# Attention products in pairs, context transpositions in twos, a reordered front and tail in a latent cross-attention kernel

**Profile.** How to read it: one execution, slowest core, us unless ns; L and a number is a source line. 1 busy time by engine, 2 the same in 40 slices (tenths; PEclk the granted TensorE clock), 3 DMA queues, 4 the chain that set the end, 5 groups by cost and what they waited for, 6 DMA issues and landing times.

```text
span 345.0 us, 7433 instructions
## 1 busy us (share of the span) xinstructions
PE 333.9 (97%) x2580; PEld 266.2 (77%) x2580; DVE 256.7 (74%) x452; ACT 250.6 (73%) x1164; POOL 50.9 (15%) x61
## 2 busy tenths in 40 slices
PE   7989899999999999999999999999999999889996
PEld 7878678888888888888887788688788888636555
DVE  2898879985998699869876784478655755647993
ACT  3456299887889688879887598687899898935300
POOL 8003011111111111111111021111111111202000
DMA  7998931396439644993496549473634344840001
GB/s 255 293 273 207 206 79 38 96 202 147 101 88 201 150 98 104 196 269 93 105 202 205 162 128 219 101 275 78 210 96 101 91 102 112 251 175 1 2 0 61
DMA packets 43287, 49.78 MB, mean 144 GB/s; under 512 B 5097, under 2 KB 24817, under 8 KB 43121
## 3 DMA queue, kind: packets, MB, share of 16 engines
q1 hardware_dynamic: 43232, 49.30, 56.3%
q10 hardware_dynamic: 16, 0.00, 0.0%
HBM read 23.60 MB, written 0.52 MB: 70 GB/s over the span
## 4 chain that ended last, share of the span: by engine, by line
PE 89%; DVE 5%; ACT 4%; issue 1%; POOL 0%; POOLq 0%
PE score L829 14%; PE att L836 9%; PE proj L758 8%; PE proj L760 8%; PE proj L759 8%; PE proj L768 8%; PE proj L770 8%; PE proj L769 8%; ACT ex L689 2%; PE score L803 2%; PE score L776 2%; PE att L776 1%; DVE q0S L1224 1%; PE proj L993 1%; PE score L1011 1%
## 5 line engine op out<-in xcount | busy, mean ns | idle before, releaser
L689 ACT ACTIVATE ex<-score,negmax 128x128 f32<-128x128 f32 x512 | 181.4, 392 | 42.6 <-DVE negmax L1384 42.0
L689 ACT ACTIVATION_READ_ACCUMULATOR ex<-score,negmax 128x1 f32 x512 | 117.8, 230 | 0.0
L1384 DVE TENSOR_REDUCE negmax<-score 128x4 f32<-128x512 f32 x128 | 86.1, 680 | 30.1 <-PE score L829 30.1
L491 POOL TENSOR_TENSOR vn<-v,rsums 128x512 f32<-128x512 f32 x31 | 33.9, 1094 | 221.6 <-DVE rsums L1392 221.6
L768 PE MATMUL proj<-wkv_hi,ctxT_hi 128*128 128x512 f32 (+1 forms) x144 | 53.5, 371 | 1.5 <-DVE v L1192 1.5
L770 PE MATMUL proj<-wkv_hi,ctxT_lo 128*128 128x512 f32 (+1 forms) x144 | 53.2, 369 | 0.0
L769 PE MATMUL proj<-wkv_lo,ctxT_hi 128*128 128x512 f32 (+1 forms) x144 | 53.1, 369 | 0.0
L760 PE MATMUL proj<-ctxT_hi,wkv_lo 128*128 128x512 f32 x120 | 47.5, 396 | 0.0
L758 PE MATMUL proj<-ctxT_hi,wkv_hi 128*128 128x512 f32 x120 | 47.5, 396 | 0.0
L759 PE MATMUL proj<-ctxT_lo,wkv_hi 128*128 128x512 f32 x120 | 47.5, 396 | 0.0
L829 PE MATMUL score<-q1S,kS 128*128 128x256 f32 x192 | 35.3, 303 | 0.0
(11 more groups left out here) (255 smaller groups left out, 423.4 us busy)
## 6 DMA issues: line engine op xcount, KB each, us to landing
kS<-k_hi SPq DMA_DIRECT2D x120, 64.0 KB, 2.1
kS<-k_hi SPq DMA_DIRECT2D x60, 128.0 KB, 2.4
kS<-k_lo SPq DMA_DIRECT2D x58, 128.0 KB, 2.3
raw<-in_ctx SPq DMA_DIRECT2D x28, 256.0 KB, 5.0
raw<-in_ctx SPq DMA_DIRECT2D x1, 1024.0 KB, 5.0
ex<-in_L_xattn_Wkv SPq DMA_DIRECT2D x2, 512.0 KB, 7.2
v<-in_L_xattn_Wq SPq DMA_DIRECT2D x1, 1024.0 KB, 10.2
ex<-in_L_xattn_Wkv SPq DMA_DIRECT2D x1, 1024.0 KB, 11.9
```

What stands on the lines that cost most here:

```text
L491: nc.gpsimd.tensor_tensor(vn[:, q % 2].rearrange("p t (j d) -> p t j d", j=HG), v[:, u % 2, :, m * P:(m + 1) * P].rearrange("p t (j d) -> ...
L689: ins = nc.scalar.activation(ex[:, q % 2, t, j], score[t][:, j * TQ:(j + 1) * TQ], ACT.Exp, bias=negmax[:, t, j:j + 1], accum_out=sums[:, ...
L1384: nc.vector.tensor_reduce(negmax[:, t], score[t][:].rearrange("p (j q) -> p j q", j=HG), AX.X, ALU.max, negate=True).then_inc(maxed, 1)
```

**Starting point.**

| | before |
|---|---|
| time, median of 3 (lowest, highest) | 346.56 us (346.44, 346.73) |
| the profiled execution | 346.69 us, its span 345.0 us |
| busy: TensorE | 333.9 us, 97% |
| VectorE | 256.7 us, 74% |
| ScalarE | 250.6 us, 73% |
| GpSimd | 50.9 us, 15% |
| TensorE's share of the chain that ended last | 89% |
| granted clock of TensorE | 1.00 |

**Computes.**

```python
def reference(x, ctx, ...):          # x (2,128,512), ctx (2,2048,512), f32
    # cross-attention, 16 heads of 32
    q = heads(layernorm(x) @ Wq + bq)
    k, v = heads(ctx @ Wkv + bkv)
    scores = einsum('bhqd,bhkd->bhqk', q, k) / sqrt(32)
    attn = softmax(scores, axis=2)   # over the QUERIES, for each key
    x = x + merge(einsum('bhqk,bhkd->bhqd', attn, v)) @ Wo + bo
    # self-attention: heads 0-3 local with a causal mask, heads 4-15 causal linear
    # (blocks of 64: softmax(q), elu(k)+1, contexts of the blocks before)
    x = x + concat(local(...), linear(...)) @ aWo + abo
    # rows and weights rounded to fp6 in blocks of 32
    return x + quant(layernorm(x)) @ quant(W).T + bias
```

**Change tried.** The number of buffers for the exponentials (`ex`) goes from two to three. Up to quarter 28, `mix` is called twice at the end of every second quarter in place of once at the end of each. The raw context gets two buffers, and its transpositions come two in a slot (slots 10 and 12 of a unit), their high parts in slots 13 and 14, their low parts in 15 and 16; reloads start at slot 4 and wait for the pieces that used the buffer's last content. The weight quantisation takes 9 of 16 slots of a unit, in place of 7 of 8. In the front the first 128 weight columns are loaded ahead of the context, x is normalised earlier, its transposes come ahead of the last key piece, and GpSimd adds a bias to x after the first value scaling. In the tail one matmul with the identity, one filler and a copy by ScalarE are replaced by one addition of VectorE that writes the rows into their bank; some calls change places.

```diff
 PLANES = 3
...
+EX = 3
+PAIRED = 28
...
-TURN = {slot_of(u, 0, 6 + 2 * c): (c, u + 2) for u in range(UNITS - 2) for c in range(C)}
-LOW_BEHIND = 2
+RELOAD, TURN = 4, {10: (0, 1), 12: (2, 3)}
+HIGH, LOW = {13: (0, 1), 14: (2, 3)}, {15: (0, 1), 16: (2, 3)}
+LAST_TURN = SLOTS * (UNITS - 2)
...
+def chunks_at(table, g):
+    return [(c, g2 // SLOTS + 2) for g2 in (g // SLOTS * SLOTS, g // SLOTS * SLOTS - SLOTS)
+            if 0 <= g2 < LAST_TURN for c in table.get(g - g2, ())]
...
 QUANT_STEPS = 11
-QUANT_SLOTS = [g for g in range(3, ALL_SLOTS) if g % 8 != 5][:QUANT_STEPS * C]
...
-WEIGHT_TURN = (62, 64, 65, 67)
+QUANT_IN = (2, 3, 4, 5, 6, 7, 8, 11, 14)
+QUANT_SLOTS = [g for g in range(3, 74) if g % SLOTS in QUANT_IN or g > 64][:QUANT_STEPS * C]
...
+WEIGHT_TURN = (78, 81, 82, 83)
...
 ROWS_1 = (120, 124)
-CROSS_1 = (122, 126)
+CROSS_1 = (122,)
...
-        raw = sb("raw", [P, UT, E])
...
+        with ExitStack() as until_turned:
+            raw = until_turned.enter_context(nc.sbuf_tensor("raw", [P, 2, UT, E], F32))
...
         vn = sb("vn", [P, 2, UT, HG * D])
-        ex = sb("ex", [P, 2, UT, HG, TQ])
+        ex = sb("ex", [P, EX, UT, HG, TQ])
...
         ex_f = ex[:].rearrange("p n t j q -> p (n t j q)")
-        wkv_raw = ex_f.rearrange("p (c n) -> p c n", c=C)
+        wkv_raw = ex_f[:, 0:2 * C * E].rearrange("p (c n) -> p c n", c=C)
...
-        wo_sb = (over_q[:], raw[:])
+        wo_sb = (over_q[:], raw[:, 0])
...
         lv_bank = (att[0], att[1])
-        gv_bank = (att[0], proj[0])
+        gv_bank = (att[0], att[0])
...
         ctx_blocks = ctx_in.rearrange("b (n d j) (i r) -> n b i d j r", n=UNITS_PER_B, d=D, i=HG)
-        blocks_raw = raw[:].rearrange("p t (q r) -> p (t q) r", r=P)
-        natural_raw = raw[:].rearrange("p t (m k) -> p t k m", k=C)
-        chunk_raw = raw[:].rearrange("p t (q a k) -> p k (t q) a", k=C, a=D)
+        blocks_raw = [raw[:, par].rearrange("p t (q r) -> p (t q) r", r=P) for par in range(2)]
+        natural_raw = raw[:, 1].rearrange("p t (m k) -> p t k m", k=C)
+        chunk_raw = [raw[:, par].rearrange("p t (q a k) -> p k (t q) a", k=C, a=D) for par in range(2)]
...
         def _(sp):
+            def last_use(u):
+                return max(NUM["K", C - 1, u], NUM["V", UT - 1, u]) + 1
...
                 else:
-                    sp.wait_ge(turned, turned_at(C - 1, u - 1))
+                    sp.wait_ge(piece, last_use(u - 2))
                 for i in range(HG):
-                    sp.dma_start(blocks_raw[head_rows(i)], ctx_blocks[u % UNITS_PER_B, u // UNITS_PER_B, i]
+                    sp.dma_start(blocks_raw[u % 2][head_rows(i)], ctx_blocks[u % UNITS_PER_B, u // UNITS_PER_B, i]
...
-            sp.dma_start(raw[:], context(0)).then_inc(first_loaded, 16)
-            load_wkv(0, slice(0, 2 * P))
+            load_wkv(0, slice(0, P))
+            sp.dma_start(raw[:, 1], context(0)).then_inc(first_loaded, 16)
+            load_wkv(1, slice(P, 2 * P))
             sp.dma_start(xt[:], x.rearrange("b p e -> p b e")).then_inc(x_loaded, 16)
-            load_wkv(1, slice(2 * P, E))
+            load_wkv(2, slice(2 * P, E))
...
             reload_raw(1)
-            load_wkv(2, slice(E, 2 * E))
+            load_wkv(3, slice(E, 2 * E))
...
             move_queries(0, q_hi_places[4:], q_hi[:, 0])
-            reload_raw(2)
...
                 sp.dma_start(weight_blocks[head_rows(i)], fW_blocks[i]).then_inc(fw_loaded, 16)
-            sp.wait_ge(done["bias_added"], B)
-            sp.dma_start(bias_rows[:, 1], abo.partition_broadcast(P)).then_inc(abo_loaded, 16)
             for g in range(ALL_SLOTS):
+                if g % SLOTS == RELOAD:
+                    u = g // SLOTS
+                    if u + 2 < UNITS:
+                        reload_raw(u + 2)
+                    elif u + 2 == UNITS:
+                        sp.wait_ge(piece, last_use(u))
+                        sp.dma_start(wo_sb[1], weight(xWo)).then_inc(w_loaded["o", 1], 16)
...
                     move_keys(*PLAN[g][1:])
-                if g in TURN:
-                    c, u = TURN[g]
-                    if c == C - 1 and u + 1 < UNITS:
-                        reload_raw(u + 1)
-                    if c == C - 1 and u + 1 == UNITS:
-                        sp.wait_ge(turned, turned_at(c, u))
-                        sp.dma_start(wo_sb[1], weight(xWo)).then_inc(w_loaded["o", 1], 16)
...
-            pool.wait_ge(xn_ready, B)
-            pool.wait_ge(rows_loaded, 16 * 3)
-            for b in range(B):
-                add_bias(1, b)
...
                 scale(q)
+                if q == 0:
+                    pool.wait_ge(xn_ready, B)
+                    pool.wait_ge(rows_loaded, 16 * 3)
+                    for b in range(B):
+                        add_bias(1, b)
...
             ffn_power(0)
-            pool.wait_ge(done["rows_kept"], 1)
-            add_bias(1, 1)
...
             def split_weight(n):
-                act.wait_ge(wkv_loaded[n // 2 if n < C else 2], 16)
+                act.wait_ge(wkv_loaded[(0, 1, 2, 2)[n] if n < C else 3], 16)
...
             def split_turned(c, u):
-                act.wait_ge(turned, turned_at(c, u))
+                act.wait_ge(turned, turned_at(C - 1, u))
...
-            split_T(0, 0)
             split_weight(0)
-            for c in range(1, C):
+            for c in range(C):
...
             split_weight(3)
-            for m in range(1, C):
+            for m in range(1, C - 1):
...
                                      ).then_inc(xT_out, 1)
+            split_K(C - 1, 0)
...
                 act.wait_ge(maxed, g + 1)
-                if t == 0 and q >= 2:
-                    act.wait_ge(mixed, B + q - 1)
+                if t == 0 and q >= EX:
+                    act.wait_ge(mixed, B + q - EX + 1)
                 for j in range(HG):
-                    ins = nc.scalar.activation(ex[:, q % 2, t, j], score[t][:, j * TQ:(j + 1) * TQ], ACT.Exp,
+                    ins = nc.scalar.activation(ex[:, q % EX, t, j], score[t][:, j * TQ:(j + 1) * TQ], ACT.Exp,
...
                     split_K(*PLAN[g][1:])
-                if g in TURN:
-                    split_turned(*TURN[g])
+                for c, u in chunks_at(HIGH, g):
+                    split_turned(c, u)
...
             nc.scalar.activation(flat3(normT[:, 1, C // 2:]), late_bank[:, E // 2:], ACT.Copy).then_inc(done["norm_T_late"], 1)
-            act.wait_ge(done["norm_ready"], B)
-            nc.scalar.activation(xt[:, 1], cross_bank[1][:], ACT.Copy).then_inc(done["rows_kept"], 1)
...
             gv_out(1)
+            gq_T_out(1)
...
             lv_out(1)
-            gq_T_out(1)
...
-            for m in range(C):
+            for m in range(C - 1):
...
                 ins.then_inc(xT_done, 1)
+            first_keys(C - 1)
...
                     ins = nc.tensor.matmul(att[b][D * j:D * j + D, m * TQ:(m + 1) * TQ],
-                                           vn[:, q % 2, t, j * D:(j + 1) * D], ex[:, q % 2, t, j],
+                                           vn[:, q % 2, t, j * D:(j + 1) * D], ex[:, q % EX, t, j],
...
                 pe.wait_ge(scaled, q + 1)
+                if q > QUARTERS - C:
+                    pe.wait_ge(done["rows_1"], q - (QUARTERS - C))
...
                 if b:
-                    pe.wait_ge(done["rows_kept"], 1)
+                    pe.wait_ge(rows_step[0], 1)
...
-            def self_rows():
...
-                pe.wait_ge(done["bias_added"], B + 2)
-                pe.wait_ge(done["gv_out"], B)
-                nc.tensor.matmul(self_bank[1][:], ident[:], xt[:, 1], start=True, stop=False)
...
                 pe.wait_ge(awo_loaded, 16)
...
+                if b:
+                    pe.wait_ge(done["rows_kept"], 1)
...
                     ins = nc.tensor.matmul(self_bank[b][:], attnT[b][:, m], aWo_sb[:, m],
-                                           start=m == 0 and b == 0, stop=m == (0 if b else C - 1))
+                                           start=m == 0 and b == 0, stop=m == (0 if b else C - 1),
+                                           skip_group_check=b == 1)
...
                 pe.wait_ge(done["quantised"], b + 1)
+                if b == 0:
+                    pe.wait_ge(done["gv_out"], B)
...
                 if t == UT - 1 and q:
-                    mix(q - 1)
+                    if q <= PAIRED and q % 2 == 0:
+                        mix(q - 2)
+                    if q > PAIRED or q % 2 == 0:
+                        mix(q - 1)
...
             pe.wait_ge(done["w_turned"], C)
-            cross(1, range(C - 2, C - 1))
+            cross(1, range(1, 2))
+            cross(1, range(2, 3))
...
             ins.then_inc(mixed, 1)
-            self_proj(0, range(1, 2))
             cross(1, range(C - 1, C))
-            self_proj(0, range(C // 2, C))
+            self_proj(0, range(1, C))
             norm_T(1)
-            keep_clock(1, proj[1], xt_filler)
+            dots_mask()
...
             global_v(1)
```

(42 more changed lines are left out.)

**After the run.**

| | before | after |
|---|---|---|
| time, median | 346.50 us (346.10 to 346.73, n=4) | 355.36 us (355.33 to 355.95, n=4) |
| profiled execution; its span | 346.69; 345.0 us | 355.35; 353.6 us |
| busy: TensorE / VectorE / ScalarE | 333.9 / 256.7 / 250.6 us | 332.1 / 254.3 / 248.8 us |
| span less TensorE's busy time | 11.1 us | 21.5 us |

The account below looks back on a forecast made before the run. TensorE, busy for 97% of the span, was taken to bound the long middle. Savings of 4.2 + 1.3 + 0.4 = 5.9 us, less half a microsecond, gave 346.6 - 5.4 = 341.2 us, range 338.8 to 344.2.

Parts of the forecast that it names:

- the pairs' 4.2 us: Middle: attention products in 14 pairs save run and switch costs on TensorE, 4.2 us, between 2.8 and 4.6.
- Half a microsecond in all: Deduction from the forecast saving for waits that a TensorE ahead of the other engines will meet.
- The front, 1.3 us forecast: Front: earlier normalisation and GpSimd's moved additions save 1.3 of TensorE's 2.4 us of waits.
- The tail, 0.4 us forecast: Tail: dropping the 1.06 us identity product, against a later local softmax and two moved output products, saves 0.4 us.
- The way to slower that was named: Middle: two transpositions in one slot make TensorE wait 0.8 us in each of 14 pairs, 352.4 us; slower 0.07.

**Why the prediction was wrong.**

**The main cause.** The change gave the raw context a buffer that it shares with the high parts, which forces its 1 MB reload into slots 4 to 10 of each unit (a unit has 16), ahead of the key copies in the same queue. The copies land late, VectorE stands still because the one buffer of low key parts isn't free (16.7 us in 6 waits, up to 7.9 us, against 8.7 us and at most 2.6 us before), and softmax and TensorE follow. Near the end of batch 0 a 1 MB weight load stands directly ahead of the reload and makes it worst; about 1.6 us of the loss there is TensorE's granted clock, which was at half for 3 us after TensorE had stood still. With a second buffer for the low part alone (taken from the last layer's weight, a quarter of which that kernel lacks) the changed kernel took 348.3 us in place of 355.4; with the weight load moved six slots forward alone 350.1 us; with both 343.5 us, below the 346.5 us of the kernel before. That is shown. That the reload ahead of them makes the copies late is shown too: with the copies issued first, the last low copy landed 6.8 us after the high part in place of 10.4, and the wait on the copies fell from 16.7 to 7.2 us, but the reload then held the transpositions for 11.8 us and the kernel took 360.0 us. Behind 1 MB, 2.1 and 2.9 us of the 3.5 and 4.1 us of lateness are the sync engine still issuing the reload when the key piece is ready. Whether the slower landing that makes up the rest is the queue's order or shared transfer engines was not isolated.

**TensorE bounds the middle, the others have slack, and all of the pairs' 4.2 us lies on the chain.** This step failed. It was read from a profile of an order in which the copies were late only at times, and never so late that TensorE had to wait. The size of the saving was right: 0.33 us a pair was estimated, and two quarters without a wait went from 16.45 to 16.10 us. But TensorE was no longer the bound at the unit borders: with the pairs undone in the changed kernel the time was 354.9 us, hardly different, and with both repairs in place (the second buffer and the earlier weight load) the pairs were worth 1.9 us (343.5 against 345.4).

**What was missing from the sum.** The move of the reload had no term at all. Half a microsecond in all was taken off for the waits that a TensorE ahead of the others would meet, and the transfers of the middle were not looked at. VectorE's 8.7 us of waits on the low copies already stood in the trace of the kernel before, off the path. The middle of the changed kernel is 11.4 us longer (quarters 2 to 28), where 4.2 us less was forecast. Even with both repairs it is only 0.2 us shorter than before: the borders of the units, and two waits of 1.5 and 0.9 us in batch 0's self-attention that the kernel before did not have, take what the pairs save.

**The front, 1.3 us forecast.** Near: both of TensorE's waits there, 1.5 and 0.9 us, are gone. After quarter 2 the kernel is 1.9 us ahead, and without the first pair's 0.35 that is about 1.6 us. How much of it came from the earlier normalisation and how much from the loads was not separated.

**The tail, 0.4 us forecast.** Right in direction: 0.7 us less from the last instructions of the last attention product to the end. Which of the moves there gave it was not tested.

**The way to slower that was named.** It put 0.8 us a pair on the transpositions in twos, 352.4 us in all. The direction is what happened, the mechanism is a small part: TensorE waited 4.4 us for low parts of the context, and 1.1 us once VectorE no longer waited for its key buffer. That 352.4 lies near the measured 355.4 us is luck.

**The account.** 1.9 us gained up to quarter 2 (the first pair included), 0.9 us gained behind quarter 28, the middle 11.4 us longer with the pairs' gain already in it: 11.4 - 2.8 = 8.6 us, as the spans of the two profiled executions differ (345.0 and 353.6 us). The medians differ by 8.9.

**What to carry to other kernels.**

A saving on the bounding engine is worth what the others' margin allows, so list first the waits of the engines beside it, and their longest, and ask which of them a moved transfer makes longer. When a change lets two tensors share memory, write down for each the slot at which it becomes free and the slot at which it must be full: a window that shrinks puts the transfer ahead of others in its queue, and an engine that takes its work in order stops wholly for a small late copy. Count the time to issue the transfer, too: here four issues took 2.6 us, during which the copies behind them could not start. If the order of two transfers only exchanges the waits, free the buffer that they block, or take a third transfer out of the window.

**What the runs showed that was not expected.**

After TensorE had stood still for 3.3 us, waiting for the copied keys, its granted clock in the changed kernel was at half for some 3 us. Busy time by stretch (the column behind POOL is the granted clock, then the DMA share and GB/s):

```profile
160.00:165.00 5.00, 1.82 (x64) 1.55 (x60) 0.00 (x0) 0.00 (x0) 0.00 (x0) 0.99 0.79 172
165.00:168.00 3.00, 2.90 (x8) 2.46 (x9) 2.93 (x4) 1.51 (x8) 0.00 (x0) 0.50 0.62 161
168.00:169.00 1.00, 1.00 (x5) 0.77 (x5) 1.00 (x3) 0.00 (x0) 0.00 (x0) 0.86 0.51 119
```

0.50 is the lower of the two levels, 1.2 GHz, for 3 us, and 0.86 for one more: up to 3 x 0.5 + 0.14 = 1.6 us of work at full clock lost behind one long wait. With the output weight loaded six slots earlier there was no such wait and the clock stayed at 1.00 in the whole run, so up to 1.6 of the 5.2 us that this gave back may be clock. The ten executions with the second buffer alone, where TensorE still stood 3.2 us once, differ in the same way: two had a mean clock of 1.00 and took 346.4 and 346.7 us, five had 0.995 and took 347.6 to 348.8, three had 0.99 and took 349.5 to 349.7.

Six key copies took 5.99 us to issue behind 2 MB of transfers, the first of them 2.8 us, and mostly 3.7 us elsewhere: the engine that issues was itself held. That the queue was full is the likely reason, but not shown. And a run of 64 attention instructions takes 1.89 us where two runs of 32 take 2.02, so about 0.13 us goes with each run, beside 0.2 us at the change to the score products (the first score set behind a product takes 0.55 us in the trace of the kernel before, others 0.35).
